# x loaded from ScalarE's queue, the third weight sum split anew, and the token scales' products moved behind the transposes

### Which function is being tuned?

```python
def _act_quant(x):       # per token
    s = 127.0 / jnp.clip(jnp.max(jnp.abs(x), axis=-1, keepdims=True), 1e-05)
    return jnp.clip(jnp.round(x * s), -128.0, 127.0) / s
def _weight_quant(w):    # one scale for the whole matrix
    s = 1.0 / jnp.clip(jnp.mean(jnp.abs(w)), 1e-05)
    return jnp.clip(jnp.round(w * s), -1.0, 1.0) / s
def _bitlinear(x, w):
    return jnp.einsum('bnc,oc->bno', _act_quant(x), _weight_quant(w))
...
x = x + _L0_attn_ref(_layernorm(x), w_qkv, w_proj)      # qkv, causal softmax, projection
x = x + _L0_xattn_ref(_layernorm(x), ctx_1024, Wq, Wk, Wv, Wo, gq, gk)
x = x + _L0_ffn_ref(_layernorm(x), ...)
```

### What was edited?

x is issued from ScalarE's queue, ahead of its table load, and SyncE begins with the three weight blocks. ScalarE sums the first weight block ahead of the layer norm's logarithm, and takes 352 columns of the third block, VectorE 160. On TensorE the products that spread the token scales move from ahead of the sums to behind the transposes of `xq`, in the place of three warm-up products; between the sums there are 0, 2, 1 and 0 warm-up products where there were 0, 2, 2 and 0. ScalarE copies the transposed x ahead of the token scales.

```diff
-WARM_SUMS = 2
-WARM_SIGNS = 3
+WARM_SUMS = (0, 2, 1, 0)
-ACT_SHARE = 160
+ACT_SHARE = 352
...
         def _(sp):
-            sp.dma_start(x_sb[:], x).then_inc(ld_x, 16)
             for i in range(3):
                 sp.dma_start(w_raw[:, i], w_selfT[i]).then_inc(ld_self[i], 16)
...
         def _(act):
+            act.dma_start(x_sb[:], x).then_inc(ld_x, 16)
             act.preload_act_table_set("natural_log_exp_and_others")
...
+            weight_magnitudes(0)
             act.wait_ge(cst_zero, 1)
             act.wait_ge(a_mv_r, 1)
             act.activation(a_ln[:], a_mv[:, 1:2], ACT.Ln, bias=eps_col[:]).then_inc(a_ln_r, 1)
...
-            weight_magnitudes(0)
             weight_magnitudes(1)
             weight_magnitudes(2)
+            act.wait_ge(xq_tp, 1)
+            act.activation(flat(xqT[:]), at[0][:].bitcast(BF16)[:, 0:KT * P], ACT.Copy).then_inc(xqT_r, 1)
             act.wait_ge(a_row_mm, 1)
             act.activation(a_row[:], ring[0][:, 0:P], ACT.Copy).then_inc(a_row_r, 1)
             act.activation(a_both[:], ring[0][:, P:P + PAIR], ACT.Copy).then_inc(a_both_r, 1)
-            act.wait_ge(xq_tp, 1)
-            act.activation(flat(xqT[:]), at[0][:].bitcast(BF16)[:, 0:KT * P], ACT.Copy).then_inc(xqT_r, 1)
...
             warm(WARM_MASKS, pair[0])
-            pe.wait_ge(a_tok_r, 1)
-            (five products of a_tok into ring[0], a_row_mm)
             pe.wait_ge(ones_r, 1)
             for i in range(4):
-                if i in (1, 2):
-                    warm(WARM_SUMS, pair[0])
+                warm(WARM_SUMS[i], pair[0])
...
             (transposes of xq, xq_tp)
-            warm(WARM_SIGNS, pair[0])
+            pe.wait_ge(a_tok_r, 1)
+            pe.matmul(ring[0][:, 0:P], a_tok[:].to_broadcast([P, P]), ident[:], start=True, stop=True)
+            for b in range(PAIR):
+                for q in range(2):
+                    last = pe.matmul(ring[0][halves[q], P + b:P + b + 1], ident[:, halves[b]], a_tok[:],
+                                     start=True, stop=True)
+            last.then_inc(a_row_mm, 1)
```

### What does the profiler show before the change?

How to read it: one execution, slowest core, us unless ns; L and a number is a source line. 1 busy time by engine, 2 the same in 40 slices (tenths; PEclk the granted TensorE clock), 3 DMA queues, 4 the chain that set the end, 5 groups by cost and what they waited for, 6 DMA issues and landing times.

```text
span 58.8 us, 1527 instructions; the slowest of 8 cores (58.3 to 58.8 us)
## 1 busy us (share of the span) xinstructions
PE 53.9 (92%) x577; PEld 39.2 (67%) x577; DVE 38.3 (65%) x117; ACT 30.8 (52%) x93; POOL 13.5 (23%) x37
## 2 busy tenths in 40 slices
PE   1999998999999999999999999999999999996900
PEld 0333674967663999647999999959666666694400
DVE  3769235997977999799964148274994540488630
ACT  5325442025799444686263664997389634057100
POOL 6883000000036993009329000000000000000400
PEclk9999999999999999999999999999999999999998
DMA  0693998999999999999840000000000000000002
GB/s 0 187 103 155 312 277 191 304 366 309 321 362 309 348 312 323 332 293 324 267 163 32 0 11 0 0 0 0 11 0 0 0 0 0 0 0 0 0 0 89
DMA packets 3302, 8.38 MB, mean 143 GB/s; under 512 B 496, under 2 KB 1120, under 8 KB 3296
## 3 DMA queue, kind: packets, MB, share of 16 engines
q1 hardware_dynamic: 3296, 8.30, 48.6%
HBM read 8.17 MB, written 0.13 MB: 141 GB/s over the span
## 4 chain that ended last, share of the span: by engine, by line
PE 90%; DVE 2%; issue 1%; ACT 1%; DVEq 0%
PE bank L927 13%; PE bank L939 12%; PE bank L873 10%; PE bank L895 6%; PE bank L883 6%; PE bank L980 6%; PE bank L948 4%; PE bank L1027 3%; PE bank L958 3%; PE bank L910 3%; PE bank L1046 2%; PE bank L972 2%; PE bank L1073 2%; PE bank L1093 2%; PE bank L991 1%; PE bank L1009 1%
## 5 line engine op out<-in xcount | busy, mean ns | idle before, releaser
L927 PE MATMUL bank<-Wo_sb,vT 128*64 128x256 f32 x64 | 8.4, 388 | 0.0
L873 PE MATMUL bank<-warm_in 128*128 128x512 bf16 x18 | 7.1, 533 | 1.2 <-DVE warm_in L608 1.2
L939 PE MATMUL bank<-xc2T,Wq_sb 128*128 128x128 f32 x64 | 7.9, 276 | 0.0
L939 PEld LDWEIGHTS bank<-xc2T,Wq_sb 128*128 128x128 f32 x64 | 7.5, 192 | 0.4 <-issue 0.4
L358 POOL TENSOR_TENSOR k_sq<-k_tok 128x512 f32<-128x512 f32 x4 | 4.7, 1187 | 12.8 <-ACT k_tok L410 12.8
L437 ACT ACTIVATE Pb<-bank,b_shift,q_ss 128x64 f32<-128x64 f32 x16 | 6.3, 412 | 1.2 <-DVE b_shift L773 1.2
L382 POOL TENSOR_TENSOR x2b<-x,bias_sb 128x256 f32<-128x256 f32 x1 | 0.7, 726 | 22.0 <-DVE gate L848 22.0
L927 PEld LDWEIGHTS bank<-Wo_sb,vT 128*64 128x64 f32 x64 | 4.0, 136 | 2.4 <-issue 1.1
L365 POOL TENSOR_TENSOR k_tok<-k_tok,k_ss 128x512 f32<-128x512 f32 x4 | 4.1, 1039 | 5.9 <-DVE k_ss L541 5.9
L749 DVE COPY qT<-bank 128x512 f32<-128x512 f32 x4 | 2.8, 692 | 3.7 <-PE bank L939 3.7
L873 PEld LDWEIGHTS bank<-warm_in 128*128 128x128 bf16 x18 | 2.2, 135 | 3.8 <-issue 2.5
(11 more groups left out here) (191 smaller groups left out, 104.3 us busy)
## 6 DMA issues: line engine op xcount, KB each, us to landing
Wo_sb<-Wo SPq DMA_DIRECT2D x4, 512.0 KB, 15.2
Wq_sb<-Wq SPq DMA_DIRECT2D x4, 512.0 KB, 14.9
Wk_sb<-Wk SPq DMA_DIRECT2D x2, 512.0 KB, 8.2
Wv_sb<-Wv SPq DMA_DIRECT2D x2, 512.0 KB, 10.7
w_raw<-w_selfT SPq DMA_DIRECT2D x3, 256.0 KB, 4.9
ffn_sb<-ffn_w SPq DMA_DIRECT2D x1, 374.0 KB, 17.1
wp_raw<-w_projT SPq DMA_DIRECT2D x1, 256.0 KB, 9.4
bias_sb<-ffn_bias SPq DMA_DIRECT2D x1, 131.0 KB, 16.9
```

The lines of the kernel that those rows point to most:

```text
L873: pe.matmul(to[:], warm_in[:, 0:P], warm_in[:], start=True, stop=True)
L927: last = pe.matmul(dst[halves[q], b * DIM:(b + 1) * DIM], vT[:, 2 * hp + q, halves[b]], Wo_sb[:, 2 * hp + q, :], start=True, stop=True)
L939: last = pe.matmul(at[j % 2][:, q * P:(q + 1) * P], Wq_sb[:, j, k, q * XD:(q + 1) * XD], xc2T[:, k, :], start=k == 0, stop=k == KT - 1)
```

### How long did it take before?

| What | Before |
|---|---|
| Median of 3 runs (all) | 60.78 us (60.55, 60.78, 64.89) |
| Profiled execution's own time, its span | 60.6 us, 58.8 us |
| Granted TensorE clock, by core | 0.992 to 1.000 |
| Busy share: TensorE, VectorE, ScalarE, GpSimd | 92%, 65%, 52%, 23% |
| Chain of waits that ended last, TensorE's share | 90% |
| SyncE's issue of x | at 0.74 us, 0.38 us long |
| SyncE's issues of the three weight blocks | from 1.17 us, 1.36 us long |
| First use of x; first, second and third weight block | 3.30 us; 4.58, 6.57 and 7.83 us |
| Ten warm-up products from 1.19 us | 4.45 us |
| Two warm-up products at 8.48 us | 0.45 us |
| Magnitudes of the projection weights, first use | 13.37 us |

### Did it help?

Faster: a run takes 0.7% less time than it did.

| What | Before | After |
|---|---|---|
| Median (20 runs each) | 60.66 us | 60.34 us (59.83 to 61.94) |
| Ratio of times, 95% interval | | 0.993 [0.9904, 0.9955] |
| Profiled execution: its time, spans of its cores | 60.6 us, 58.3 to 58.8 us | 61.94 us, 57.2 to 60.2 us |
| Mean span of a core (full clock) | 58.36 us (331 spans) | 57.96 us (153 spans) |
| First use of x, range over the 8 cores traced | 3.05 to 3.67 us | 4.20 to 5.70 us |

A forecast was written before the change was run, and what follows sets the result against it. Ahead of the first self-attention products the order of work on TensorE was taken as the bound. Gains of 0.5 and 0.2 us, less perhaps 0.1 us, made about 0.6 us off 60.6: 60.0 us, range 59.4 to 60.7 us.

The forecast's parts named there:

- the forecast's two gains, 0.5 and 0.2 us: Ahead of the first self-attention products: 0.5 us from the last two sums ending sooner, 0.2 us from SyncE's earlier weight issues.
- TensorE's order, said to be worth 0.5 us: Ahead of the sums: token scales' 0.68 us and one warm-up product leave TensorE's list, sums start with their data, 0.5 us gained.
- The last two sums, said to end near 8.8 us: Third weight block: ScalarE's 352 columns ready near 8.45 us, then the last two sums (0.35 us) end near 8.8 us.
- Weights 0.2 us earlier through SyncE's earlier issue: Weight loads: issues start about 0.4 us sooner without x; half counted, 0.2 us, as transfer engines are shared with x.
- The quantized x has over 2 us to spare: Layer norm: the first logarithm waits for the first weight block, but the quantized x has over 2 us to spare.
- The token scales' products hidden behind the signs: Behind the sums: transposes and token scales take about 0.2 + 0.68 us, signs still end last, nothing is lost.
- the gain kept on TensorE's chain: From 10.23 us to 53 us the chain runs on TensorE with hardly a gap, so the gain is kept.
- The projection weights as a loss of perhaps 0.1 us: Later chain: the projection weights' magnitudes, late by their load, hold ScalarE up, taking perhaps 0.1 us off the gain.
- The way to the slower side, a lower clock: TensorE's clock falls while waiting on the third block: sign products 4 us instead of 2.02, scores longer, about 63 us.

### Why was the prediction right, and where its steps were off?

The forecast was 60.0 us, 0.6 us less than before; measured were 60.34 us and, by the ratio, 0.42 us less. The main cause of the measured gain is the one it named first: TensorE's own list, with the token scales' products in it, ended later than the weight sums that it waited for. With these products moved behind the transposes and nothing else changed the kernel had a ratio of 0.9962 [0.9933, 0.999], and a core's mean span fell from 58.36 to 58.07 us, 0.29 of the 0.40 us of the whole change (57.96 us). With x on ScalarE's queue on top of that it was 58.06 us, so the queue gained nothing. The rest (the new deal of the third sum, one warm-up product less, the first sum ahead of the logarithm) is worth about 0.1 us together, which the runs did not split. So the forecast's two gains, 0.5 and 0.2 us, came out as 0.3 us and nothing.

- TensorE's order, said to be worth 0.5 us: the mechanism was right, the size too large. It was read from one execution, whose cores had a mean span of 58.59 us, 0.23 us above the mean of before. TensorE had been slow for long at its start: ten warm-up products took 4.45 us in seven of its eight cores, where in the seven other executions traced two to five cores came to 4.4 us or more. In its eighth core they took 3.83 us, and the last two sums followed their data at once:

```profile
1.19 3.83 PE L873 MATMUL bank<-warm_in 128*128 128x512 bf16 x10 [1.19 <-DVE warm_in L608]
...
7.86 0.52 DVE L649 TENSOR_REDUCE wsum<-w_raw 128x1 f32<-128x352 f32 x1 [1.80 <-DMA w_raw<-w_selfT]
...
8.34 0.60 PE L1009 MATMUL bank<-wsum,ones 128*128 128x1 f32 x4
...
8.98 0.16 DVE L571 TENSOR_SCALAR below_at<-bank 128x1 f32<-128x1 f32 x1 [0.60 <-PE bank L1009]
```

  There the threshold, VectorE's first step from the sums to the signs, followed VectorE's first read of the third weight block by 1.12 us, and that core had nothing to gain from the order. In the mean of the eight cores this distance fell from 1.53 to 1.23 us with the move alone.
- The last two sums, said to end near 8.8 us, about 1.0 us behind the read of the third block: with 352 columns on ScalarE the threshold started 1.28 us behind it at best, since ScalarE's read of its accumulator ends 0.59 us after the start and both remaining products, 0.61 us, follow it. With the old deal the distance was 1.12 us at best. What the new deal does is to shorten VectorE's list behind a late x: from x's first use to the threshold it is 3.62 us instead of 3.88 us.
- Weights 0.2 us earlier through SyncE's earlier issue: this term failed for the block that counts. With x put back ahead of them on SyncE's queue the three blocks landed at 4.92, 6.19 and 7.01 us in the mean of eight cores, in the whole change at 4.49, 5.55 and 7.05 us. The sums wait for the third. Executions also differ by more than the term: in the one traced before the third block was read at 7.33 to 7.98 us, but with x and the weights issued in that same order and only the products moved at 6.89 to 7.54 us.
- "The quantized x has over 2 us to spare": this step failed. x was read at 4.20 to 5.70 us instead of 3.05 to 3.67 us, the threshold came earlier, and VectorE's part of the third sum stands behind x's chain. In three of eight cores the threshold followed x by 3.61 or 3.62 us without a wait. With that part of the sum given to ScalarE the distance was 3.13 or 3.14 us. Whether it costs the kernel time isn't shown: with x put back on SyncE's queue, and so early again, the ratio was 0.9973 [0.9934, 1.0012], no better than the whole change's 0.993 [0.9904, 0.9955].
- The token scales' products hidden behind the signs, and the gain kept on TensorE's chain: held in most cores. In a core at full clock the sign products started 0.93 us behind the threshold's start, as before (0.92 us), and from their start to the end it was 48.41 us in the median of the eight cores traced, before 48.44 us.
- The projection weights as a loss of perhaps 0.1 us: more than enough for most cores, far too small for a few. The sign products start earlier than before, and these weights do not land so much earlier. One core of the changed kernel began its sign products at 8.94 us and read these weights at 13.62 us; its span was 58.8 us, the longest at full clock and 1.6 us above that of a core that began at 8.83 us. In the executions traced of all variants three cores of 64 read them over 4.6 us behind the start of the sign products, and from there to the end these three took 0.8 to 1.5 us longer than the median of their eight cores. Before, no core read them over 3.3 us behind that start. With these weights loaded earlier it was 3.2 us at most, and the ratio was 0.9905 [0.9871, 0.9939], which is not clear of the whole change's.
- The way to the slower side, a lower clock: it was real, and this change stood close to it. In one core of the profiled execution the sign products took 3.55 us at half clock. A mean clock under 0.985 was found in 7 of 160 cores with the change, 7 of 96 with the products moved alone, 14 of 96 with x put back on SyncE's queue, and 5 of 336 before; what brings it about in these the runs don't settle. With x moved to ScalarE's queue and TensorE's order left alone, TensorE waited up to 2.11 us for the token scales in the cores traced, 21 of 40 cores had a mean clock under 0.985, and the kernel took 64.72 us, ratio 1.0677 [1.0618, 1.0735].

### What carries over to other kernels?

An engine that is busy up to a wait can be the cause of a late result even where its work is small: compare the time at which its input was ready with the time at which its list got there, in all cores of the trace, and look at the spans of other executions, since the traced one can be an extreme. Moving the small load to a second queue delayed it by 1.6 us, brought the first two of three large loads forward by 0.4 and 0.6 us, and left the last where it was. The work here hung on the last, so such a move pays only if an early load is what is waited for, if what waits for the small load has slack on every engine's list, and above all if TensorE isn't made to stand still for it. When the metric is the slowest core, size a gain by what each core's chain allows: an earlier start can run into the next load, here that of the projection weights.

### What did the runs show of the hardware?

- TensorE's pace at the start differs from core to core though the granted clock reads 1.00 in the stretches from 1 us on: a product of 512 columns took 0.43 us at first and 0.22 us later (two in 0.45 us), and ten of them took 3.83 to 4.45 us in the cores traced before. The page "TensorE: Matmul & The Clock Gate" of the Trainium skill, section "What's actually happening", says that the lower level is the default and activity releases the higher one; the pace of the products agrees, the clock column doesn't show it.
- With x moved to ScalarE's queue and TensorE's order left alone, TensorE of one core stood still for 2.11 us and then ran from about 8 to 14.8 us at a granted clock of 0.50. The length of the wait alone didn't decide it: three cores of that execution fell to 0.50 after 1.40, 1.48 and 1.65 us, and three kept their clock after 1.67, 1.72 and 1.74 us. In core 6 of the changed kernel it fell without so long a wait, after two microseconds at busy shares of 0.77 and 0.84 and one at 1.00:

```profile
7.00:8.00 1.00, 0.77 (x6) 1.00 0.98 305
8.00:9.00 1.00, 0.84 (x5) 1.00 1.02 262
9.00:10.00 1.00, 1.00 (x14) 1.00 0.90 254
10.00:11.00 1.00, 0.77 (x10) 0.61 1.00 344
11.00:12.00 1.00, 1.00 (x12) 0.50 1.01 305
```

Core 5 had shares of 0.82, 0.78 and 0.77 in the same three stretches and kept its clock. What parts the two is not settled here.

- A start 0.15 us later, measured against GpSimd's, cost 0.87 us in one core of 64: VectorE's threshold of the projection weights took 0.48 us where it began 0.18 us ahead of GpSimd's square, which then took 1.20 us, and 1.35 us where it began 0.03 us ahead of a square that took 1.04 us.
- A small load on a queue of its own was not done sooner. x (128 KB), issued from ScalarE's queue at the time of the first weight block (256 KB) from SyncE's, landed 0.17 to 0.26 us behind that block in all eight cores, at 4.70 us in the mean; with x at the head of SyncE's queue, ahead of the weights, it landed at 3.14 us.
